# State-space form of a 4096-tap convolution, TensorE transposes and GpSimd normalising in an eight-core layer kernel

## What was changed

- The convolution works in blocks of 512 channels. Inside a block the product with the first 512 taps stays (`ttoep` is now 128 x 512). What earlier blocks give to a later one goes through a state of 128 numbers per row: `drive` (TensorE, `lnT` times a 512 x 128 table) makes each block's state, `hops` carries it on to the later blocks, and one matmul with `readout` (128 x 512) adds it to each output group. `pair`, `tdn`, `tup` and the sharing are gone.
- The setup also computes the state's matrix, its powers by repeated squaring in float32, the drive table, six hop matrices and the readout; about 70 small VectorE operations stand ahead of the divisions, and 32 float32 matmuls (`readback`) between the two Fourier steps.
- Normalising x for the first norm and scaling x by D move from ScalarE to GpSimd, two halves of 2048 each. In tiles 0 to 13 GpSimd also adds four of the eight groups (1, 2, 4, 5), from a copy that ScalarE makes; before it made six additions per tile in tiles 1 to 12.
- The second norm is written by ScalarE straight into `act`, turned block by block by TensorE into one PSUM bank and copied back by ScalarE (`turn_rows`, `keep_columns`). The second DMA transpose is gone.
- The output groups use three PSUM banks instead of five. The load of tile i+2 is issued one group earlier, the statistics of x are taken earlier, and the order of the work inside the tile is new on every engine.

```diff
 
-CONVB = (0, 1, 5, 2, 3)
+OUTB = (0, 5, 1)
+STA, STB, TRB, INB = 2, 3, 4, 7
...
+
+def flat(order):
+    return [w.split("*")[0] for w in order for _ in range(int(w.split("*")[1]) if "*" in w else 1)]
+
+
+def pe_done(name, n):
+    return setup_count(PE_SETUP, name, n)
+
+
+def act_done(name, n):
+    return setup_count(ACT_SETUP, name, n)
+
...
-
-
-def conv_bank(i, kind, k):
-    return CONVB[(CONV.index((i, kind, k)) + 4) % 5]
+BY_POOL = (1, 2, 4, 5)
+STATS = ((0,), (), (1,), (3, 2), (), (4,), (6, 5), (7,))
+
+
+def by_pool(i, og):
+    return i < 14 and og in BY_POOL
+
+
+def pool_adds(i, og):
+
+    return sum(by_pool(j, o) for j in range(i + 1) for o in range(NOG) if j < i or o <= og)
+
+
+def vector_adds(i, og):
+
+    return 8 * i + og + 1 - pool_adds(i, og)
+
...
+    transpose_x(1, 1)
     for i in range(NI):
         for og in range(NOG):
-            if i == 13 and og == 1:
-                e.wait_ge(g.s_cv, 8 * 13)
-                e.wait_ge(g.s_pa, 72)
+            if i == 15 and og == 3:
+                e.wait_ge(g.s_cv, 120)
                 load_bias(0)
-            if i >= 1 and og == 1:
-                transpose_x(ln2_event(i - 1), g.act[i - 1])
-            if 1 <= i < 15 and og == (5 if i in SHARED else 6):
-                e.wait_ge(g.s_cv, 8 * i)
-                transpose_x(ln1_event(i + 1), g.lnT[(i + 1) % 2])
-            e.wait_ge(g.s_ce, 8 * i + og + 1)
+            if 1 <= i < 15 and og in (5, 6):
+                if og == 5:
+                    e.wait_ge(g.s_cv, 8 * i)
+                transpose_x(i + 1, og - 5)
+            added(e, g, i, og)
             e.dma_start(out=g.r_scr.ap()[i, og], in_=g.xb[xbuf(i)][:, og * 512:(og + 1) * 512]
                         ).then_inc(g.s_rs[xbuf(i)], 16)
-            if og == 3 and i >= 1 and i + 2 < NI:
+            if og == 2 and i >= 1 and i + 2 < NI:
                 e.wait_ge(g.s_rs[xbuf(i - 1)], 128 * ((i - 1) // 3 + 1))
-                e.wait_ge(g.s_ln, 2 * (ln2_event(i - 1) + 1))
+                e.wait_ge(g.s_n2, 2 * i)
                 load_x(i + 2)
-    e.wait_ge(g.s_rs[2], 128 * 5)
-    transpose_x(31, g.act[15])
 
     def load_r(M):
         og, i = r_index(M)
...
+    def normalise_x(i, h):
+        o = 8 * (i % 2)
+        if h == 0:
+            e.wait_ge(g.s_ab, i + 1)
+        if i:
+            e.wait_ge(g.s_tr[h], 16 * i)
+        cols = slice(h * 2048, (h + 1) * 2048)
+        e.tensor_scalar(g.lnb[:, cols], g.xb[xbuf(i)][:, cols], g.col1[:, o + 3:o + 4], g.col1[:, o + 4:o + 5],
+                        ALU.mult, ALU.add).then_inc(g.s_n1, 1)
+
+    def scale_x(i, h):
+        o = 8 * (i % 2)
+        x = g.xb[xbuf(i)][:, h * 2048:(h + 1) * 2048]
+        e.wait_ge(g.s_n1, 2 * i + h + 1)
+        e.tensor_scalar(x, x, g.col1[:, o + 6:o + 7], g.col1[:, o + 7:o + 8], ALU.mult, ALU.add).then_inc(g.s_xs, 1)
+
+    def add_part(i, og):
+        if not by_pool(i, og):
+            return
+        n = pool_adds(i, og)
+        x = g.xb[xbuf(i)][:, og * 512:(og + 1) * 512]
+        e.wait_ge(g.s_pc, n)
+        e.wait_ge(g.s_xs, 2 * i + og // 4 + 1)
+        e.tensor_add(x, x, g.part[n % 2][:]).then_inc(g.s_pa, 1)
+
+    normalise_x(0, 0)
+    normalise_x(0, 1)
+    scale_x(0, 0)
+    scale_x(0, 1)
+    normalise_x(1, 0)
+    normalise_x(1, 1)
+    for i in range(14):
+        add_part(i, 1)
+        add_part(i, 2)
+        if i:
+            normalise_x(i + 1, 0)
+            normalise_x(i + 1, 1)
+        add_part(i, 4)
+        scale_x(i + 1, 0)
+        add_part(i, 5)
+        scale_x(i + 1, 1)
+    normalise_x(15, 0)
+    normalise_x(15, 1)
+    scale_x(15, 0)
+    scale_x(15, 1)
 
...
-                         bias=src[:, o + 4:o + 5], scale=src[:, o + 3:o + 4]).then_inc(g.s_ln, 1)
-
     def ln1(i):
-        rstd(g.s_var1, i + 1, 8 * (i % 2), g.col1)
-        normalise_x(i, 8 * (i % 2), g.col1, ln1_event(i))
-
-    def scale_x(i):
         o = 8 * (i % 2)
+        rstd(g.s_var1, i + 1, o, g.col1)
         e.activation(g.col1[:, o + 6:o + 7], g.col1[:, o + 3:o + 4], AF.Identity,
-                     bias=g.col[:, 2:3], scale=g.col[:, 1:2]).then_inc(g.s_a, 1)
-        n_a.up()
-        e.activation(g.col1[:, o + 7:o + 8], g.col1[:, o + 4:o + 5], AF.Identity, scale=g.col[:, 1:2]).then_inc(g.s_a, 1)
-        e.wait_ge(g.s_a, n_a.up())
-        for h in range(2):
-            x = g.xb[xbuf(i)][:, h * 2048:(h + 1) * 2048]
-            e.activation(x, x, AF.Identity, bias=g.col1[:, o + 7:o + 8],
-                         scale=g.col1[:, o + 6:o + 7]).then_inc(g.s_xs, 1)
-
-    def ln2(i):
-        rstd(g.s_var2, i + 1, 8 * i, g.lnst)
-        if i + 1 in SHARED:
-            part_copy(i + 1, 1)
+    def normalise_rows(i, h):
+        if h == 0:
+            rstd(g.s_var2, i + 1, 8 * i, g.lnst)
+            if i == 14:
+                e.wait_ge(g.s_rs[2], 128 * 5)
+        cols = slice(h * 2048, (h + 1) * 2048)
+        e.activation(g.act[i][:, cols], g.xb[xbuf(i)][:, cols], AF.Identity,
+                     bias=g.lnst[:, 8 * i + 4:8 * i + 5], scale=g.lnst[:, 8 * i + 3:8 * i + 4]).then_inc(g.s_n2, 1)
+
+    def keep_columns(i, b, bank):
+        e.wait_ge(g.s_t2, 4 * i + b + 1)
+        e.copy(g.act[i][:, b * 1024:(b + 1) * 1024], bfv(g, bank, 0, 1024)).then_inc(g.s_t2e, 1)
+
+    def group_copy(i):
+        e.wait_ge(g.s_ua, i + 1)
+        if i:
+            e.wait_ge(g.s_hop, 2 * i)
+        e.copy(g.group[:, 0:512], PB[STA][:])
+        e.copy(g.group[:, 512:768], PB[STB][:, 0:256]).then_inc(g.s_ue, 1)
...
-    scale_x(1)
-    for i in range(1, 15):
-        ln2(i - 1)
-        if i in SHARED:
-            part_copy(i, 2)
-        ln1(i + 1)
-        if i in SHARED:
-            part_copy(i, 3)
-        route_exp(i - 1)
-        scale_x(i + 1)
-        route_copy(i - 1, i - 1)
-    ln2(14)
+    keep_power(8)
+    keep_power(9)
+    e.wait_ge(g.k_pe, pe_done("drive", 1))
+    e.copy(g.drive[:], PB[0][:]).then_inc(g.k_act, 1)
+    e.wait_ge(g.k_act, act_done("power", 10))
+    e.wait_ge(g.k_pe, pe_done("hops", 1))
+    e.copy(g.a34[:], PB[1][:, 0:256]).then_inc(g.k_act, 1)
+    e.copy(g.hop[:, 0:128], g.fb[9][:, 128:256])
+    e.copy(g.hop[:, 128:256], g.fb[10][:, 128:256])
+    e.wait_ge(g.k_act, act_done("hops", 1))
+    e.copy(g.hop[:, 256:512], g.a34[:])
+    e.wait_ge(g.k_pe, pe_done("hops", 2))
+    e.copy(g.hop[:, 512:768], PB[1][:, 256:512]).then_inc(g.k_act, 1)
+    e.wait_ge(g.k_pe, pe_done("fourier", 2))
+    e.copy(g.kmat_bf[:], PB[7][0:32, 0:128]).then_inc(g.k_act, 1)
+    group_copy(0)
+    ln1(1)
+    e.wait_ge(g.k_pe, pe_done("flip", 1))
+    e.copy(g.ttoep[:], PB[6][:]).then_inc(g.k_act, 1)
+    for i in range(NI):
+        state_copy(i)
+        if i:
+            normalise_rows(i - 1, 0)
+        part_copy(i, 1)
+        part_copy(i, 2)
+        if i:
+            normalise_rows(i - 1, 1)
+            if i < 15:
+                ln1(i + 1)
+            keep_columns(i - 1, 0, TRB)
+            keep_columns(i - 1, 1, TRB)
+        part_copy(i, 4)
+        if i:
+            keep_columns(i - 1, 2, TRB)
+            keep_columns(i - 1, 3, TRB)
+        part_copy(i, 5)
+        if i:
+            route_exp(i - 1)
+            route_copy(i - 1, i - 1)
+        if i < 15:
...
 
     step(e.memset(g.col[:, 0:1], EPS))
     step(e.memset(g.col[:, 2:3], 1.0))
-    e.memset(g.zrow[:], 0.0).then_inc(g.k_zero, 1)
+    e.memset(g.zrow[:], 0.0).then_inc(g.k_dve, 1)
+    def mark(inst):
+        inst.then_inc(g.s_v, 1)
...
         e.wait_ge(g.k_ad, c + 1)
-        e.reciprocal(g.kg_xx[:, cols], g.kg_xx[:, cols]).then_inc(g.k_rc, 1)
-        e.wait_ge(g.k_rc, c + 1)
-        e.wait_ge(g.k_xy, c + 1)
-        e.tensor_mul(g.kg_y[:, cols], g.kg_y[:, cols], g.kg_xx[:, cols]).then_inc(g.k_dy, 1)
...
     def aggregate(i, o, ready, count, signal):
         e.wait_ge(ready, count)
         step(e.bn_aggr(g.lnst[:, o:o + 2], g.st6[:, i * 48:(i + 1) * 48]))
         e.tensor_scalar(g.lnst[:, o + 2:o + 3], g.lnst[:, o:o + 1], -1.0, None, ALU.mult).then_inc(signal, 1)
 
-    def conv_epilogue(i, og):
+    def conv_add(i, og):
+        if by_pool(i, og):
+            return
         x = g.xb[xbuf(i)][:, og * 512:(og + 1) * 512]
...
     for i in range(NI):
+        later = 1 <= i < 15
         for og in range(NOG):
-            conv_epilogue(i, og)
-            s = og - (0 if i in SHARED else 3)
-            if 0 <= s <= 2 and 1 <= i < 15:
-                x_stats(i + 1, (0, 2, 5)[s], (2, 5, 8)[s])
-            if 1 <= i < 15 and og == 5:
+            conv_add(i, og)
+            for o in STATS[og] if i < 14 else (og,):
+                conv_stats(i, o)
+            if later and og < 2:
+                x_stats(i + 1, (2, 5)[og], (5, 8)[og])
+            if i >= 1 and og == 6:
                 route_max(i - 1)
-            first = 3 if i == 15 else 4
-            if first <= og < first + 4 and i >= 2:
-                for gi in (2 * (og - first), 2 * (og - first) + 1):
-                    in_scale(i - 2, g.act[i - 2], gi, in_bank(i - 2, gi))
```

(232 more changed lines are left out.)

552 lines of the change are left out of this document (346 added, 206 removed).

## The computation

```python
x = x + s4(layernorm(x))                  # a causal convolution along the 4096 channels
x = x + ffn(layernorm(x))                 # sign weights, scales in and out by a router
x = x + attention_over_heads(layernorm(x))
x = x + ffn(layernorm(x))

def s4(u):                                # Lambda, p, q, B, Ct: 64 complex numbers each
    Omega = exp(-2j*pi*arange(L)/L)       # L = 4096
    g = 2/step * (1-Omega)/(1+Omega);  c = 2/(1+Omega)
    cauchy = lambda v: (v / (g[:, None] - Lambda)).sum(-1)
    k00, k01, k10, k11 = cauchy(conj(Ct)*B), cauchy(conj(Ct)*p), cauchy(conj(q)*B), cauchy(conj(q)*p)
    K = ifft(c * (k00 - k01 * k10 / (1 + k11))).real
    return causal_conv(u, K) + D[0]*u

def ffn(x):
    r = softmax(x @ gate_w.T)             # 8 experts
    return (x * (r @ in_scale)) @ sign(weight).T * (r @ out_scale) + bias
```

## The kernel as it stood

| | before |
|---|---|
| time, median of 2 runs | 4176.88 us (3850.41 and 4503.35) |
| the profiled execution, its own time | 3831.89 us |
| its span, slowest core | 3830.3 us |
| span of the eight cores | 3793.4 to 3830.3 us |
| PE busy, share of the span | 3689.1 us, 96% |
| DVE busy | 1734.5 us, 45% |
| ACT busy | 804.7 us, 21% |
| POOL busy | 721.1 us, 19% |
| mean granted TensorE clock | 0.991 (slowest core) |
| DMA in 80 to 500 us | 87.58 MB, mean 209 GB/s, the main queue at 86.4% of 16 engines |

### Its profile

One profiled execution on the slowest core, in us unless ns is written; L12 is line 12 of the kernel. 1 busy time (PEld: TensorE's weight loads), 2 busy tenths in 40 slices (PEclk: granted clock), 3 DMA queues, 4 the chain that ended last, 5 costly groups with the idle time before them and its releaser, 6 DMA issues.

```text
span 3830.3 us, 60623 instructions; the slowest of 8 cores (3793.4 to 3830.3 us)
## 1 busy us (share of the span) xinstructions
PE 3689.1 (96%) x21323; PEld 1889.1 (49%) x21464; DVE 1734.5 (45%) x2830; ACT 804.7 (21%) x1100; POOL 721.1 (19%) x887
## 2 busy tenths in 40 slices
PE   5999999999999998999999999999989999999998
PEld 3444444444444444444444444444444444468887
DVE  4777643343444444654322222232345344455555
ACT  3555444323111114000000000000033111111111
POOL 3334102212101100000000015534500010111110
PEclk9999999999999999999999999999989999999999
DMA  5998978778455447996544456877764544445552
GB/s 153 218 224 222 209 165 201 181 189 210 153 159 166 150 150 201 216 201 130 107 77 73 77 99 169 183 194 176 184 202 152 169 147 150 147 142 177 183 177 92
DMA packets 383431, 629.70 MB, mean 164 GB/s; under 512 B 163650, under 2 KB 165122, under 8 KB 381090
## 3 DMA queue, kind: packets, MB, share of 16 engines
q1 hardware_dynamic: 285074, 347.71, 30.0%
q0 software_dynamic: 63760, 211.01, 27.9%
q10 hardware_dynamic: 34304, 67.12, 5.4%
HBM read 551.44 MB, written 167.78 MB: 188 GB/s over the span
## 4 chain that ended last, share of the span: by engine, by line
PE 85%; DMA 5%; DVE 5%; issue 2%; ACT 1%; POOL 1%; DVEq 0%; SPq 0%; ACTq 0%; POOLq 0%
PE PB L1880 34%; PE PB L1954 20%; PE PB L2079 11%; PE PB L2175 9%; PE PB L1840 3%; DMA lnT<-lnb 3%; PE PB L2098 3%; DMA rq<-r_scr 1%; PE PB L1894 1%; PE PB L1833 1%; PE PB L1786 1%; DVE st L1313 1%; POOL wtmp L836 1%; ACT lnb L959 1%; PE PB L1853 1%
## 5 line engine op out<-in xcount | busy, mean ns | idle before, releaser
L1880 PE MATMUL PB<-sgn,act 128*128 128x512 fp8e4 x4096 | 913.4, 380 | 1.9 <-DVE act L1406 1.0
L1954 PE MATMUL PB<-act,wa 128*128 128x512 bf16 x3584 | 782.2, 380 | 1.1 <-DVE rch L1447 1.1
L1880 PEld LDWEIGHTS PB<-sgn,act 128*128 128x128 bf16 x4096 | 389.7, 98 | 464.5 <-issue 14.6
L1954 PEld LDWEIGHTS PB<-act,wa 128*128 128x128 bf16 x3584 | 351.1, 98 | 424.6 <-issue 4.8
L2079 PE MATMUL PB<-ring,act 128*128 128x512 bf16 x1999 | 450.0, 382 | 3.0 <-issue 0.5
L1880 PE MATMUL PB<-half,act 128*128 128x512 fp8e4 x2048 | 452.8, 380 | 0.0
L2079 PEld LDWEIGHTS PB<-ring,act 128*128 128x128 bf16 x2048 | 198.9, 98 | 236.7 <-issue 5.4
L1880 PEld LDWEIGHTS PB<-half,act 128*128 128x128 bf16 x2048 | 197.3, 98 | 233.6 <-issue 6.0
L1440 DVE TENSOR_TENSOR PB<-PB,osc 128x512 f32<-128x512 f32 x192 | 133.3, 694 | 367.9 <-PE PB L1880 367.9
L1840 PE MATMUL PB<-ttoep,lnT 128*128 128x512 bf16 (+3 forms) x1127 | 229.3, 352 | 33.2 <-DMA lnT<-lnb 28.9
L1030 ACT CAST osc<-PB 128x512 bf16<-128x512 f32 x186 | 97.0, 593 | 762.5 <-PE PB L1802 762.5
(11 more groups left out here) (182 smaller groups left out, 3344.1 us busy)
## 6 DMA issues: line engine op xcount, KB each, us to landing
rch<-r_scr SPq DMA_DIRECT2D x352, 256.0 KB, 4.5
r_scr<-rch SPq DMA_DIRECT2D x256, 256.0 KB, 4.5
wa<-wqkv_pk POOLq DMA_DIRECT2D x112, 512.0 KB, 5.9
xb<-x_in SPq DMA_DIRECT2D x16, 2048.0 KB, 11.9
r_scr<-xb SPq DMA_DIRECT2D x128, 256.0 KB, 3.4
ring<-wffn_pk POOLq DMA_DIRECT2D x64, 512.0 KB, 13.1
rh<-r_scr ACTq DMA_DIRECT2D x32, 1024.0 KB, 5.8
rq<-r_scr ACTq DMA_DIRECT2D x64, 512.0 KB, 5.8
```

Of the source, the lines that this page charges most:

```text
L1880: mm = e.matmul(PB[b][:], z[:, c * 128:(c + 1) * 128], w[:, cc * 512:(cc + 1) * 512], start=(c == 0), stop=(c == CH - 1))
L1954: mm = e.matmul(PB[a_order(h, hp) % 6][:], g.wa[a_slot(n)][:, cc * 128:(cc + 1) * 128], mov, start=(c == 0), stop=(c == CH - 1))
```

## Forecast, written ahead of the run

The prediction took a loop of latencies in tiles 2 to 12 to bound the first 530 us, the only part changed. It summed -38 - 5 + 25 - 16 to about -34 us, giving 3805 us, range 3740 to 3880.

## Measured

The edit cost 1.4% of the run time.

The change made the kernel slower by 1.4%: the ratio to the kernel before is 1.0138, 95% interval 1.0109 to 1.0167. The medians over all runs are 3901.94 us (21 runs) and 3863.44 us (20 runs); the ratio leaves out the executions of either kernel that the chip disturbed, which reach 4500 us. The profiled execution has a span of 3905.2 us on its slowest core; the median span of the eight cores rose from 3810.6 to 3874.6 us, by 64 us.

What follows compares the result with a forecast made beforehand.

Steps and rivals of the forecast that it cites:

- Within 2%: Whole kernel: time within 2% of the kernel before, chance 0.65, beside 0.25 for faster and 0.10 for slower.
- The stage is a loop of latencies: Tiles 2 to 12: normalise, transpose, convolve, normalise the next, 28.4 us a tile; TensorE's savings pay only by shortening this loop.
- A turn of 24 to 27 us: Convolution stage: each tile falls from 28.4 to about 25.5 us, 13 x 2.9 = 38 us less over tiles 2 to 14.
- two tiles bound by TensorE: Unshared tiles 13 and 14, bound by TensorE before the change, gain about 5 us more.
- The first part of the turn: From transposes' landing: drive, hops, state copy, second norm and ScalarE's finish of the next tile's statistics, about 12 us.
- load and transposes together: In each turn, the load of x and the transposes still need 14 us, the transposes starting 8 us behind the load.
- GpSimd's half of a norm: First norm in each turn: one half of 2048 columns on GpSimd takes 2.5 to 3 us, at most about 5.
- The strongest way to the slower side: GpSimd needs nearly 5 us a half, a turn becomes about 32 us, kernel 3890 us; slower by over 2% had 0.10.
- Setup 25 us longer: Before the convolution: small VectorE operations, float32 readback and squarings add some 25 us; tiles 0 and 1 give 16 back.
- The ring's first weights: At the convolution's end: the 21 us for the first ffn weights stay, hidden as before or slightly better.

## Review

### Why the prediction was wrong

The forecast was 3805 us, 34 us less than the kernel before; the changed kernel takes 1.4% more (ratio 1.0138, 1.0109 to 1.0167), a median of 3902 us. Within 2% was rightly held to be the likeliest outcome, but on the wrong side of it.

**The main cause.** The forecast missed most in the convolution stage. There a tile's turn is a chain of waits between the engines, and the change took work off TensorE and the DMA engines but made this chain longer. TensorE's busy time between 120 and 440 us fell from 293 to 215 us and the DMA share from 0.93 to 0.62, but a tile went from 27.5 to 30.3 us (tiles 2 to 12, median of the cores), 28 us in ten tiles. The longer setup adds 25 us and the wait for the ffn's weights 10. The chain is: 14.5 us from the landing of a tile's transposes to the next tile's norm on GpSimd (drive, first group, ScalarE's copies and factors), 4.1 us for this norm, 2.0 us until the transposes are issued behind an addition and its store, and 9.7 us until they have landed (medians, tiles 3 to 12). Before the change the norm, then on ScalarE, began 10.9 us after the landing and took 4.1 as well, the first half was issued 1.9 us before its end, and the transposes took 14.0. So the transposes gained 4.3 us, and the way to their issue lost 7.5: 3.9 because both halves of the norm, an addition and a store now stand ahead of them, and 3.6 ahead of the norm. Of these 3.6 the lower clock is 1.5 (with the clock held full the norm began after 13.0 us); no run separates the rest. Where a run changed the transposes' part and left the others within 0.1 us, the turn followed it: with an eighth of x loaded it was 8.7 us and the tile 29.3; with all additions on VectorE 10.4 us and the tile 30.8.

A second chain stands behind the first: four groups go through a ScalarE copy and a GpSimd addition. With the next tile's statistics, norm and transposes moved ahead of the tile's own work the tile took 29.5 us, 0.7 less, and VectorE waited 70.3 us for those additions in place of 26.7 (120 to 440 us). With the additions on VectorE as well it took 27.4 us, the first ffn started at 542.4 us in place of 575.2, and the ratio was 1.0067 (1.0034 to 1.0099). That is 33 of the 57 us by which the ffn starts later than before the change. As the moved norm itself held up the additions, how much of the second chain was there without the move stays open. Of the other 24 us only 5 lie in the convolution (its last product at 519.9 us against 514.9 before the change), though this kernel has the longer setup as well: its turns won most of that back. The rest, 19 us, lies between the last product and the ffn, whose first weight loads were issued 18.6 us later than before the change.

Step by step:

- *The stage is a loop of latencies, and TensorE's saved work pays only through it.* Right, and it is why nothing came of that work. But the forecast took it for one loop, so that all taken out of it would be gained. With statistics, norm and transposes taken out of the chain altogether a tile was 0.7 to 1.3 us shorter, as other waits stood close behind.
- *A turn of 24 to 27 us, say 25.5, and with two tiles bound by TensorE 43 us less from tile 2 to tile 15.* This is the step that failed most: it took 22 us more (393.6 us in place of 371.2), a miss of 65 us, of the 90 to 100 in all. The first part of the turn, up to the norm, was set at 12 us and took 14.5 (drive and first group alone 4.2 us at a granted clock of 0.50). For the transposes the sum left 6 us, as load and transposes together were to take 14, of which 8 would be over at their issue. They took 9.7 us from issue to landing, and load and transposes together 16.9. The load is not most of that: with an eighth of it the transposes still took 8.7 us, as a store that waits for an addition stands between their halves; issued together, ahead of load and stores, they took 6.9. Only the last three turns gained what was forecast, 6 us for 5.
- *GpSimd's half of a norm at 2.5 to 3 us, at worst 5.* It took 2.05 us. The strongest way to the slower side was named as a slow GpSimd; the kernel became slower with a quick one. The Trainium skill, GPSIMD Engine Reference, section 3.1, puts the slowness of additions down to their two inputs sharing a read port. The trace agrees in the times: 2.47 ns an element with two inputs (1.266 us for 512), 1.00 with one (2.047 us for 2048). The widths differ, so a fixed part per instruction is in both, and no run here shows the port itself.
- *Setup 25 us longer, 16 of them won back in tiles 0 and 1.* The first product with `ttoep` came 45 us later (100.6 against 55.2 us), and 20 were won back by tile 2. Right in kind, short by 16 us in sum. The readback alone is one piece of the chain of waits after the change, 9.96 us on TensorE (core 5; start us, us, what; L2058 is the readback, whose 32 float32 products leave 64 records, L2086 a power of the readout, L2191 the convolution):

```profile
71.33 9.96 PE PB L2058 x64
...
98.66 1.20 PE PB L2086 x2
...
100.84 1.23 PE PB L2191 x4
```

- Leaving out 28 of its 32 products and three quarters of the turning brought the stage's start 9.1 us forward and the ffn's 7.4: most of this piece of the setup goes through to the end. What the other 36 us of the later start consist of, no run shows.
- *The ring's first weights stay hidden as before or slightly better.* They had not been hidden before: on every core the ffn started 2.6 us after the last of its first six loads had landed, and TensorE's convolution happened to last about as long. After the change it stood idle for 18 us (GpSimd's issues before on core 6 and after on core 5, a piece of the chain of waits after, and TensorE's timeline with the idle time before it):

```profile
506.09 3.24 POOL L802 DMA_DIRECT2D ring<-wffn_pk  x6 [80.53 <-ACT lnb L959]
```

```profile
545.15 3.28 POOL L882 DMA_DIRECT2D ring<-wffn_pk  x6 [17.85 <-ACT act L1070]
```

```profile
547.84 25.40 DMA ring<-wffn_pk
```

```profile
575.85 3.57 PE L2243 MATMUL PB<-sgn,act 128*128 128x512 fp8e4 x8 [18.11 <-ACT osc L1176]
```

- From tile 15's transposes to the ffn it took 50.2 us in place of 40.5. The idle time is not the loss: the six loads were issued 20.4 us behind these transposes in place of 15.7, and took 28 us to their last landing in place of 22. Both times their issue waited for ScalarE's second norm. Why they took longer, no run shows.

**The clock.** The granted clock of TensorE fell from 0.97 to 0.73 in the stage (120 to 440 us, slowest cores), which the forecast had not reckoned with. It follows the idle time and is a small cost, not the main cause: with idle time filled and the clock at 0.99 to 1.00 a tile took 29.1 us, 1.1 less, the ffn started 8 us earlier, and no gain showed in the time (ratio 1.0179, 1.0098 to 1.026). That the filling stands partly in the chain leaves open whether a full clock for nothing would be worth more.

What stays open: how long a tile would be with the load moved as well, what the ffn's start would gain from earlier weight loads, and the last 7 us between the medians of the spans (64) and of the ffn's start (57).

### What to carry to other kernels

- In a loop of small hand-offs between engines, less work on the busiest engine shortens nothing by itself. Follow the chain through one whole turn, and then ask what the second-longest chain is: here two moves changed a tile by 0.7 and by -0.6 us alone, and gave 2.8 us together.
- An operation moved to an idle engine inherits that engine's order. With the norm ahead of them in GpSimd's order, four additions there (1.27 us each) made a tile of 29.5 us; on VectorE (0.68 us each) it was 27.4.
- Ask what a stage's end waits for before counting on less work there: the ffn waited for its weights in both kernels, so TensorE's earlier finish became 18 us of idle time. And count a longer one-time setup nearly in full (7.4 of 9.1 us came through).

### What the runs showed of the hardware

TensorE's granted clock moved between its two levels, 1.2 and 2.4 GHz, inside every tile from 2 to 14 on all eight cores, though TensorE was busy for two thirds of the stretch. Within one turn after the change (core 5; columns: stretch, length, busy us of PE, PEld, DVE, ACT, POOL, granted clock, DMA share, GB/s):

```profile
326.00:328.00 2.00, 1.92 (x9) 0.94 (x8) 0.93 (x2) 0.96 (x3) 0.00 (x0) 0.50 0.00 0
328.00:330.00 2.00, 1.92 (x14) 0.92 (x12) 2.00 (x4) 1.34 (x5) 0.00 (x0) 0.99 0.35 131
...
332.00:334.00 2.00, 0.20 (x1) 0.00 (x0) 1.77 (x5) 2.00 (x4) 0.95 (x1) 1.00 0.00 0
334.00:336.00 2.00, 1.87 (x17) 1.29 (x17) 1.28 (x2) 1.82 (x4) 1.54 (x2) 0.72 0.34 131
336.00:338.00 2.00, 1.25 (x9) 0.50 (x8) 1.12 (x2) 1.65 (x4) 0.92 (x1) 0.50 0.40 139
```

It rose after the drive and the hops had kept TensorE busy, and fell after the stretch at 332 us in which it worked for 0.20 of 2 us. With the idle time filled it stayed at 0.99 to 1.00 from 120 to 360 us on core 3. The Trainium skill, TensorE: Matmul & The Clock Gate, Part 1, calls the throttled state the default, which activity releases; these rows agree. At the lower level a matmul of 128x512 in the drive took 0.63 us, at the full level 0.38.

The DMA queue's order counted more for the transposes than the size of the load ahead of them. With 62% of the DMA engines' time in use, the two halves took 9.7 us from the first issue to the last landing (median) with a load of 2 MB some 7 us ahead and a store between them, 8.7 us with that load cut to 256 KB, and 6.9 us when they were issued together ahead of load and stores.
